# A two-layer graph attention kernel: the mean subtracted by ScalarE, two banks for layer 2, a projection scaled by e

### Which function is being tuned?

```python
def gat_layer(x, mask, W, a_src, a_dst, bias, concat):
    xl = (x @ W).reshape(B, N, H, F)
    asrc = einsum('bnhf,hf->bnh', xl, a_src)
    adst = einsum('bnhf,hf->bnh', xl, a_dst)
    e = leaky_relu(asrc[:, :, None, :] + adst[:, None, :, :], 0.2)
    e = where(mask[..., None], e, -1e9)
    attn = softmax(e, axis=1)
    return einsum('bsdh,bshf->bdhf', attn, xl) (heads side by side) + bias

mask = (adj > 0) | eye(N)
h = maximum((x - mean) / sqrt(var + 1e-5), 0)      # x: (64, 128, 256) f32
h = elu(gat_layer(h, mask, W1, a_src1, a_dst1, b1))  # W1: (256, 512)
h = gat_layer(h, mask, W2, a_src2, a_dst2, b2)       # W2: (512, 256)
return x + h
```

### Which lines change?

ACT makes hn as Identity with a bias of minus the mean, which one new small DVE operation (neg_mean) prepares; POOL no longer does it. Layer 1's projection is scaled by e (through rstd, b1 and the attention columns), so that ELU's exponential is exp(y/e) without a bias and its cap is e; W2 is divided by e on ACT before its attention products. p_o2 gets two banks, used in turn by b % 2, in place of one and of p_mask; the turned e2 takes the scores' place. The order inside every engine's `body(t)` and the offsets are others, cut here to the core:

```diff
-        p_mask = pb("p_mask", [128, 512])
-        p_o2 = pb("p_o2", [128, 512])
-        p_rows2 = p_mask[:, 256:320].bitcast(bf16)
+        p_o2 = pb("p_o2", [128, 2, 512])
+        p_rows2 = p_o2[:, 0, 128:192].bitcast(bf16)
-        FIRST, LAST = -9, 110
+        FIRST, LAST = -33, 104
@@ POOL: hn is gone
-                    pool.tensor_scalar(hn[:, q], xs[:, b * D:(b + 1) * D], mean_var[:, g % 3, c, 0:1], None,
-                                       ALU.subtract).then_inc(S["hn_ready"], 1)
             def w2_products():
                 pool.wait_ge(S["w2_in"], 16 * 3)
+                pool.wait_ge(S["w2_scaled"], 1)
@@ layernorm_scale
-                pool.tensor_scalar(var_eps[:, :], mean_var[:, g % 3, :, 1], EPS, 0.0, ALU.add, ALU.add)
+                pool.tensor_scalar(var_eps[:, :], mean_var[:, g % 3, :, 1], EPS, 1.0 / E ** 2, ALU.add, ALU.mult)
@@ ACT
+                b = t - 10
+                    wait(act, "nm_ready", b + 1)
+                    wait(act, "hT_done", b - 1)
+                    act.activation(hn[:, q], xs[:, b * D:(b + 1) * D], ACT.Identity, bias=neg_mean[:, g % 3, c:c + 1])
-                    act.activation(elu_exp[:, q], p_o1[:, :], ACT.Exp, bias=minus_one[:, :])
+                    act.activation(elu_exp[:, q], p_o1[:, :], ACT.Exp, scale=1.0 / E)
+                if t == 11:
+                    act.wait_ge(S["w2_in"], 16 * 3)
+                    act.activation(w2[:, :, 0:DO], w2[:, :, 0:DO], ACT.Copy, scale=1.0 / E)
@@ PE, layer 2: offsets 34 (score), 36 (turn), 37 (product) become 25, 27, 28
-                    wait(pe, "e2T_ready", b)
-                    nc.tensor.transpose(p_o2[:, 128:256], e2[:, q], ident[:, :])
+                    wait(pe, "result_ready", b - 1)
+                    nc.tensor.transpose(p_o2[:, q, 0:128], e2[:, q], ident[:, :])
-                    nc.tensor.matmul(p_o2[:, 256:512], e2T[:, q], xl2[:, g % 3, c, 0:DO], start=True, stop=True)
+                    wait(pe, "result_ready", b - 1)
+                    wait(pe, "z2_ready", min(b + 3, NB))
+                    nc.tensor.matmul(p_o2[:, q, 256:512], e2T[:, q], xl2[:, g % 3, c, 0:DO], start=True, stop=True)
+                    wait(pe, "e2T_ready", b - 1)
-                    nc.tensor.matmul(p_o2[:, 0:128], pick[:, c, :], rows2[:, g % 2], start=False, stop=True)
+                    nc.tensor.matmul(p_o2[:, q, 0:128], pick[:, c, :], rows2[:, g % 2], start=False, stop=True)
@@ DVE
+                b = t - 8
+                    wait(dve, "mv_ready", b + 1)
+                    dve.tensor_scalar(neg_mean[:, g % 3, c:c + 1], mean_var[:, g % 3, c, 0:1], -1.0, None, ALU.mult)
-                    dve.scalar_tensor_tensor(out=h1T[:, q], in0=elu_exp[:, q], scalar=1.0, in1=p_o1[:, :],
+                    dve.scalar_tensor_tensor(out=h1T[:, q], in0=elu_exp[:, q], scalar=E, in1=p_o1[:, :],
                                              op0=ALU.min, op1=ALU.max)
-                    wait(dve, "z2_ready", min(b + 4, NB))
```

More of the change, by code:

```diff
@@ L160, in body @@
             def body(t):
-                b = t - 29
+                b = t - 41
+                if graph(b):
+                    wait(sp, "result_ready", b + 1)
+                    sp.dma_start(out[b], result[:, b % 4]).then_inc(S[f"stored{b % 4}"], 16)
+                b = t - 22
                 if graph(b):
@@ L176, in body @@
                       .then_inc(S[f"maskT_in{g % 2}"], 16)
[L177 to L185, removed]
+                b = t - 23
                 if graph(b):
@@ L190, in body @@
                       .then_inc(S[f"arow_in{b % 4}"], 16)
+                if t % G == 3 and group((t - 11) // G):
+                    g = (t - 11) // G
+                    if g >= 2:
+                        load_x(g)
             for c in range(KC):
@@ L273, in body @@
             def body(t):
-                b = t - 24
+                b = t - 23
                 if graph(b):
-                    g, c = b // G, b % G
                     q = b % 2
-                    wait(pool, "mv_ready", b + 1)
-                    wait(pool, "hT_done", b - 1)
-                    pool.tensor_scalar(hn[:, q], xs[:, b * D:(b + 1) * D], mean_var[:, g % 3, c, 0:1], None,
-                                       ALU.subtract).then_inc(S["hn_ready"], 1)
-                b = t - 29
+                    wait(pool, "h1T_ready", b + 1)
+                    wait(pool, "h1T_hi_ready", b + 1)
+                    wait(pool, "xl2_done", b - 1)
+                    pool.tensor_tensor(h1T_lo[:, q], h1T[:, q], h1T_hi[:, q].bitcast(fp32), ALU.subtract)\
+                        .then_inc(S["h1T_lo_ready"], 1)
+                if t == 17:
+                    w2_products()
+                if t % G == 3 and group((t - 27) // G):
+                    g = (t - 27) // G
+                    wait(pool, "xl2_ready", G * (g + 1))
+                    wait(pool, "rows2_done", g - 1)
+                    split(xl2[:, g % 3, :, DO], cols2_res[:, :], [cols2_part[:, g % 2, NP * p:NP * p + 4] for p in range(3)],
+                          3 * g, "cols2_step", "cols2_ready")
+                if t == 14:
+                    w1_low()
+                b = t - 18
                 if graph(b):
@@ L291, in body @@
                         .then_inc(S["zpre_ready"], 1)
[L292 to L300, removed]
-                    w2_low()
[L302 to L315, removed]
+                if t % G == 2 and group((t - 14) // G):
+                    g = (t - 14) // G
+                    layernorm_scale(g)
+                if t == 18:
+                    w2_low()
+                b = t - 20
                 if graph(b):
@@ L331, in body @@
             def body(t):
-                b = t - 25
+                b = t - 27
+                if graph(b):
+                    q = b % 2
+                    wait(act, "top2_ready", b + 1)
+                    wait(act, "turn2_done", b - 1)
+                    wait(act, "rden2_ready", b - 3)
+                    act.activation(e2[:, q], z2[:, q], ACT.Exp, bias=minus_top2[:, b % 4:b % 4 + 1],
+                                   accum_out=den2[:, b % 4:b % 4 + 1]).then_inc(S["e2_ready"], 1)
@@ new lines, in body @@
+                b = t - 10
+                if graph(b):
+                    g, c = b // G, b % G
+                    q = b % 2
+                    wait(act, "nm_ready", b + 1)
+                    wait(act, "hT_done", b - 1)
+                    act.activation(hn[:, q], xs[:, b * D:(b + 1) * D], ACT.Identity, bias=neg_mean[:, g % 3, c:c + 1])\
+                       .then_inc(S["hn_ready"], 1)
+                b = t - 26
+                if graph(b):
+                    g, c = b // G, b % G
+                    q = b % 2
+                    wait(act, "score2_done", b + 1)
+                    wait(act, "e2_ready", b - 1)
+                    wait(act, "top2_ready", b - 1)
+                    act.activation(z2[:, q], p_o2[:, q, 0:128], ACT.Prelu, bias=xl2[:, g % 3, c, DO + 1:DO + 2], alpha=SLOPE)\
+                       .then_inc(S["z2_ready"], 1)
@@ new lines, in body @@
+                b = t - 11
+                if graph(b):
+                    q = b % 2
+                    wait(act, "hT_done", b + 1)
+                    wait(act, "xl_done", b - 1)
+                    act.activation(hT_hi[:, q], p_hT[:, 0:D].rearrange("p (n m) -> p n m", n=KC), ACT.Relu)\
+                       .then_inc(S["hT_hi_ready"], 1)
+                b = t - 19
+                if graph(b):
+                    q = b % 2
+                    wait(act, "o1_done", b + 1)
+                    wait(act, "h1T_ready", b - 1)
+                    wait(act, "h1T_hi_ready", b - 1)
+                    act.activation(elu_exp[:, q], p_o1[:, :], ACT.Exp, scale=1.0 / E).then_inc(S["eexp_ready"], 1)
@@ new lines, in body @@
+                if t == 11:
+                    act.wait_ge(S["w2_in"], 16 * 3)
+                    act.activation(w2[:, :, 0:DO], w2[:, :, 0:DO], ACT.Copy, scale=1.0 / E).then_inc(S["w2_scaled"], 1)
+                b = t - 17
+                if graph(b):
+                    q = b % 2
+                    wait(act, "top_ready", b + 1)
+                    wait(act, "prob_ready", b - 1)
+                    for a in range(4):
+                        its = slice(a * 128, (a + 1) * 128)
+                        last = act.activation(e[:, q, its], z[:, q, its], ACT.Exp, bias=minus_top[:, q, a:a + 1],
+                                              accum_out=den[:, q, a:a + 1])
+                    last.then_inc(S["e_ready"], 1)
@@ new lines, in body @@
+                if t % G == 1 and group((t - 25) // G):
+                    g = (t - 25) // G
+                    wait(act, "rows2_done", g + 1)
+                    wait(act, "score2_done", G * (g - 1))
+                    wait(act, "e2T_ready", G * g - 1)
+                    if g == 0:
+                        wait(act, "rows2_done", 1)
```

(214 more changed lines are left out.)

202 lines of the change are left out of this document (45 added, 157 removed).

### Where does the old version spend its time?

How to read it: one execution, slowest core, us unless ns; L and a number is a source line. 1 busy time by engine, 2 the same in 40 slices (tenths; PEclk the granted TensorE clock), 3 DMA queues, 4 the chain that set the end, 5 groups by cost and what they waited for, 6 DMA issues and landing times.

```text
span 389.1 us, 10343 instructions
## 1 busy us (share of the span) xinstructions
PE 355.3 (91%) x2801; PEld 333.3 (86%) x2801; DVE 313.5 (81%) x859; ACT 317.9 (82%) x1172; POOL 341.9 (88%) x372
## 2 busy tenths in 40 slices
PE   4776899899999999999999999999999999989753
PEld 3665898899999999999999999999999999978521
DVE  1677788788998989989898999898998988977522
ACT  3129989798989999998989898999999998997321
POOL 4599999999999999999999999999999999886200
PEclk9999999999999999999999999999999999999955
DMA  6474553434525364754647372625464343331111
GB/s 196 141 149 72 150 102 114 100 97 79 152 71 163 75 169 87 138 114 102 141 91 165 85 165 76 159 79 156 95 128 112 99 95 78 82 83 42 55 41 54
DMA packets 55112, 42.35 MB, mean 109 GB/s; under 512 B 20616, under 2 KB 46864, under 8 KB 55056
## 3 DMA queue, kind: packets, MB, share of 16 engines
q1 hardware_dynamic: 55040, 41.70, 45.1%
q10 hardware_dynamic: 16, 0.00, 0.0%
HBM read 31.07 MB, written 8.52 MB: 102 GB/s over the span
## 4 chain that ended last, share of the span: by engine, by line
POOL 35%; PE 32%; issue 15%; ACT 10%; DVE 4%; DMA 2%; POOLq 1%; SPq 1%; DVEq 0%; ACTq 0%
POOL prob L322 12%; POOL zpre L289 9%; POOL hn L280 8%; PE p_xl L528 6%; PE p_xl L454 6%; PE p_o L538 5%; ACT z L340 5%; PE p_o L487 3%; PE p_xl L516 3%; POOL h1T_lo L308 3%; PE p_turn L496 3%; PE p_xl L469 3%; ACT e L379 2%; DMA b_all<-in_L_gnn_b_dram 2%; PE p_hT L462 1%
## 5 line engine op out<-in xcount | busy, mean ns | idle before, releaser
L379 ACT ACTIVATE e<-z,minus_top 128x128 f32<-128x128 f32 x256 | 99.4, 395 | 1.7 <-DVE minus_top L581 1.5
L340 ACT ACTIVATE z<-zpre,xl 128x128 f32<-128x128 f32 x256 | 81.8, 395 | 18.0 <-POOL zpre L289 17.8
L289 POOL TENSOR_TENSOR zpre<-arow,maskT 128x512 f32<-128x512 f32 x64 | 91.7, 1433 | 0.0
L308 POOL TENSOR_TENSOR h1T_lo<-h1T,h1T_hi 128x512 fp32r<-128x512 f32 x64 | 82.6, 1291 | 2.9 <-DVE h1T_hi L661 2.3
L322 POOL TENSOR_TENSOR prob<-e,rden 128x512 f32<-128x512 f32 x64 | 73.5, 1149 | 4.7 <-DVE rden L668 4.7
L538 PE MATMUL p_o<-probT,xl 128*128 128x128 f32 x512 | 68.6, 277 | 4.0 <-ACT probT L396 3.9
L538 PEld LDWEIGHTS p_o<-probT,xl 128*128 128x128 f32 x512 | 62.5, 191 | 6.3 <-ACT probT L396 5.7
L280 POOL TENSOR_SCALAR hn<-xs,mean_var 128x256 f32<-128x256 f32 x64 | 60.0, 937 | 5.6 <-PE p_hT L462 3.1
L528 PE MATMUL p_xl<-w_hi,h1T_hi 128*128 128x258 f32 x256 | 64.7, 284 | 0.0
L528 PE MATMUL p_xl<-w_lo,h1T_hi 128*128 128x258 f32 x256 | 64.1, 283 | 0.0
L454 PE MATMUL p_xl<-w_hi,hT_hi 128*128 128x260 f32 x256 | 57.3, 305 | 5.0 <-DVE xl L677 4.5
(11 more groups left out here) (81 smaller groups left out, 797.3 us busy)
## 6 DMA issues: line engine op xcount, KB each, us to landing
arow<-a_scr SPq DMA_DIRECT2D x64, 256.0 KB, 4.0
out_dram<-result SPq DMA_DIRECT2D x64, 128.0 KB, 3.6
xs<-in_x_dram SPq DMA_DIRECT2D x15, 512.0 KB, 5.3
adj_raw<-in_adj_dram SPq DMA_DIRECT2D x16, 256.0 KB, 4.5
a_scr<-xl SPq DMA_DIRECT2D x64, 2.0 KB, 3.3
arow<-in_L_gnn_W_dram SPq DMA_DIRECT2D x2, 256.0 KB, 3.2
w<-in_L_gnn_W_dram SPq DMA_DIRECT2D x1, 512.0 KB, 7.5
xs<-in_x_dram SPq DMA_DIRECT2D x1, 384.0 KB, 6.1
```

What stands on the lines that cost most here:

```text
L289: pool.tensor_tensor(slots(zpre[:, q]), arow[:, b % 4].rearrange("p (s a) -> p a s", a=4), maskT[:, g % MS, c].unsqueeze(1).to_broadcast([ ...
L308: pool.tensor_tensor(h1T_lo[:, q], h1T[:, q], h1T_hi[:, q].bitcast(fp32), ALU.subtract)\
L340: last = act.activation(z[:, q, its], zpre[:, q, its], ACT.Prelu, bias=xl[:, b % XS, 1, FEAT + a:FEAT + a + 1], alpha=SLOPE)
L379: last = act.activation(e[:, q, its], z[:, q, its], ACT.Exp, bias=minus_top[:, q, a:a + 1], accum_out=den[:, q, a:a + 1])
```

### How long did it take before?

| | before |
|---|---|
| time, median of 3 | 391.28 us |
| profiled execution | 390.88 us |
| its span | 389.1 us |
| PE matmul, busy | 355.3 us (91%) |
| POOL, busy | 341.9 us (88%) |
| ACT, busy | 317.9 us (82%) |
| DVE, busy | 313.5 us (81%) |
| mean granted TensorE clock | 0.973 |

### Did it help?

Change in run time: -4.0%.

The changed kernel takes 375.95 us (median of 4 runs, 372.67 to 378.17) against 391.49 us for the kernel before (median of 4, 389.94 to 391.81). The ratio is 0.9604, with a 95% interval of 0.9521 to 0.9686: 4% faster. The profiled execution took 378.17 us and is the slowest of the four, its span is 376.3 us against 389.1 us.

What follows compares the result with a forecast made beforehand. The prediction took POOL and PE as sharing the steady limit, with ACT almost full after the change. From 391.3 us it took 4 (steady) and 5 (drain) and added 1 (fill): about 383 us, range 375 to 393.

Steps and rivals of the forecast that it cites:

- the steady stretch: Period per graph in the middle of the run: 5.26 to about 5.20 us, 4 us less over 60 graphs.
- the drain: Last seven or eight graphs, layer 2: two banks give 2.2 us each instead of 2.87, 5 us less.
- the fill: Start of the run: hn on another engine, W2 scaled ahead of its products, POOL's changed order; 1 us more.
- GpSimd was a limit: POOL and PE share the steady limit; without hn, 0.93 us a graph, POOL needs about 4.2 us and stops limiting.
- ScalarE would end almost full: ACT gains 0.40 us a graph for hn, has 0.33 us idle, and ends near 5.2 us.
- the 5.1 us that the forecast gave for TensorE without its waits: PE's work is unchanged; with its waits on POOL gone it could fall to 5.1 us a graph.
- dropping ELU's bias: ELU's exponential on ACT without a bias saves up to 0.08 us a graph against hn's added 0.40.
- The other side: ACT becomes sole limit, period up 0.15 to 5.41 us, about 396 us; slower by over 0.5% had chance 0.14.

### Why the direction was right and the gain was twice the forecast

The forecast was 383 us from three terms: 4 us from the steady stretch, 5 us from the drain, 1 us lost in the fill. Measured were 375.95 us against 391.49, a gain of 15.5 us in place of 8.3. The time still lies in the forecast range of 375 to 393 us, but 1 us from its lower edge, and no term of the forecast led there: that is the range's width and some luck.

The main cause, in three parts. The subtraction of the mean leaves GpSimd, which had been busy 59.08 of 60 us and made ScalarE and TensorE wait; made alone in the old order, ScalarE's subtraction takes the kernel to 388.1 us. Layer 2 gets a second PSUM bank; alone this takes it to 385.1 us, and both together to 382.3 us. The rest, about 6.6 us, comes with the new orders of the operations and what is changed beside them. These orders need the subtraction off GpSimd: with it put back there, at the one place tried, and all else as changed, the kernel took 395.3 us.

- **That GpSimd was a limit and its relief would be passed on: right.** Its busy time went from 59.08 to 49.79 of 60 us, and the waits for it (ScalarE 9.3 us, TensorE's weight loads 4.8 us in 200 us) went to zero. The move of the subtraction (hn) alone, in the old order, took the steady time per graph, the period, from 5.266 to 5.170 us.
- **That ScalarE would end almost full and hold the period near 5.20 us: wrong, and this is the mis-sized steady term.** hn's cost was right: it adds 0.40 us from start to start in the changed kernel, as estimated. ScalarE is busy 59.70 of 60 us. But it is not the limit: with 0.09 us more work in each graph's ELU exponential the period was 5.145 us, as without. TensorE is: with one needless 0.11 us transpose per graph more, the period rose by 0.107 us and the kernel to 381.9 us. The period fell to 5.150 us, near the 5.1 us that the forecast gave for TensorE without its waits, so by 0.116 us a graph instead of the 0.06 that was forecast: 5.5 us over 48 graphs.
- **Why ScalarE's part was mis-sized: its slack was read from the idle row.** Busy 56.28 of 60 us gave 0.33 us of slack a graph, and the forecast's own terms then add up to 5.26 - 0.33 + 0.40 - 0.08 = 5.25 us, not to the 5.20 that was used. The slack was larger, because an operation starts about 0.1 us before the one ahead of it ends. Here is the kernel before, once without a pause and once with one:

```profile
162.65 0.36 ACT L387 ACTIVATE hT_hi<-p_hT 128x256 fp32r<-128x256 f32 x1
162.92 0.58 ACT L396 ACTIVATE probT<-p_turn 128x512 f32<-128x512 f32 x1
...
172.29 0.36 ACT L387 ACTIVATE hT_hi<-p_hT 128x256 fp32r<-128x256 f32 x1
172.81 0.60 ACT L396 ACTIVATE probT<-p_turn 128x512 f32<-128x512 f32 x1 [0.16 <-PE p_turn L496]
```

The starts of the second pair lie 0.52 us apart, 0.25 more than those of the first, and the row shows 0.16 us idle. Between 150 and 300 us such pauses add up to 0.55 us a graph by the distances of starts (0.18 ahead of probT, 0.32 ahead of layer 1's z, 0.05 ahead of ELU's exponential). An estimate with them, 5.26 - 0.55 + 0.40 - 0.08 = 5.03 us, lies below TensorE's 5.15.
- **That dropping ELU's bias helps ScalarE make room: the 0.08 us is there, but in the new orders it is worth nothing.** With the bias put back alone the kernel took 375.7 us. In the old orders it was not tested. "ScalarE: Activation LUTs" of the Trainium skill, under "What ACT_TABLE_LOAD costs", puts a per-partition pointer operand at about 93 ns; the trace agrees, with 600 ns without and 0.69 us with it for 128x512.
- **That two banks shorten the drain: right, in size too, though the count behind it was not.** Forecast were 2.2 us per graph in place of 2.87 for the last seven or eight graphs, 5 us in all. With the banks alone the drain fell from 27.80 to 22.47 us, by 5.3, and the kernel by 6.8 us; its last results came 2.05 to 2.38 us apart at half the clock. But in the kernel before only four of the last seven results came 2.87 us or more behind the one ahead, while three graphs before these gained too, at full clock, from 2.21 to 1.72 us each. The two errors nearly cancel, which is luck. The whole change cut the drain by 8.1 us, to 19.69; the other 2.8 us came with the other parts of the change.
- **Why one bank was slow.** The kernel before keeps ScalarE's read of the scores (z) and VectorE's read of the product (result) apart, so their 0.37 and 0.48 us stand one behind the other in the chain and start 0.50 us apart; in the run with two banks alone they start 0.06 us apart. "PSUM — Partial Sum Buffer" of the Trainium skill, section "PSUM bank collisions raise a hardware error", says that accesses of two different engines to one bank at the same time, on the same 32 partitions, raise an error, reads included. No run here shows a collision; the trace only shows what keeping clear of it costs.
- **What the new orders give: not priced, and this is the largest omission.** The forecast had no term for them in the steady stretch or the drain. Between the kernel before with both parts in its old order, 382.3 us, and the changed one lie about 6.6 us (3 to 10 by the intervals). About 2.6 us are steady state (period 5.200 to 5.145, times 48) and 3.4 us are drain (20.32 to 16.90), if the run with ELU's bias back is taken for the changed kernel, since its drain had the full clock nearly as the other's. Some of the 2.6 us may not be the orders: the run with both parts kept the turned score rows in hn's bank, where their copy, one in four graphs, started 0.29 us later. Which of the many moved operations does the rest was not tested.
- **That the fill would lose 1 us: not shown.** Graph 8 came 1.9 us later in the changed kernel's profile. But three runs that kept the old order were at 78.1 us as well, against 76.09; the profile of the kernel before is the odd one. Its matmuls reached their shorter duration at 17 us, those of the other three near 25 us.
- **The other side (ScalarE as sole limit, period 5.41, 396 us): did not come about**: the period was 5.150 us, and 0.09 us more on ScalarE did not move it. A period of 5.41 us did appear, with hn back on GpSimd in the new orders, where ScalarE, VectorE and GpSimd waited a little for one another and for TensorE.

### What carries over to other kernels?

A busy share near 100% names suspects, not the limit: price each by adding a known small piece of work to it; 0.09 us more on a "full" ScalarE cost nothing here, 0.11 us more on TensorE cost all of it. To see an engine's slack, compare the distances of its starts with and without a pause; the idle time leaves out the 0.1 us by which neighbours overlap. Moving one operation off a crowded engine is worth what the order of the rest can make of it: 3.9 us in the old order with one bank, 18.6 us in the new one with two (one place tried). In a drain, count the chain per item over every item that is finished in it (10 or 11 graphs here), at the clock that each will have, and look for operations that stand in line only because they share a PSUM bank.

### What did the runs show that was not expected?

TensorE starts slowly although the granted clock column reads 1.00 for the first 30 us. Here are the projections of the first and second graph in the kernel before, then of the second and fourth in the changed kernel:

```profile
13.99 0.64 PE L454 MATMUL p_xl<-w_hi,hT_hi 128*128 128x260 f32 x2
...
17.92 0.41 PE L454 MATMUL p_xl<-w_hi,hT_hi 128*128 128x260 f32 x2
```

```profile
18.61 0.64 PE L524 MATMUL p_xl<-w_hi,hT_hi 128*128 128x260 f32 x2
...
26.79 0.40 PE L524 MATMUL p_xl<-w_hi,hT_hi 128*128 128x260 f32 x2
```

The same pair takes 0.64 us at first and 0.40 us later; the step came between 15 and 17 us in one trace and between 23 and 26 us in the other. What causes it is not shown. In the drain the clock column does tell: it fell to 0.50 in some executions and stayed full in others of nearly the same kernel. The changed kernel's results then came 2.03 to 2.20 us apart at half clock, and 1.52 us apart at full clock in the run with ELU's bias back. The four runs of the changed kernel fall apart by it: 372.67 and 374.67 us with a mean clock of 1.000, 377.22 and 378.17 us with 0.983.

A record's duration can mislead as well. Between 100 and 150 us of the run with ELU's bias back every ScalarE record is about 0.2 us longer than later (e 617 ns on average against 391), while the starts stay as close as ever, 0.29 us from e to its accumulator read.
